# Indirect transfers of GpSimd without a limit on their indices, and row numbers read from the slot table

**Trace summary.** The page is one execution under the profiler, slowest core; times in us unless marked ns, Lnnn a source line. Parts: engine busy times, 40 slices in busy tenths (PEclk is TensorE's granted clock), DMA queues, the critical chain, the costliest instruction groups (busy, mean ns, idle before and its releaser), DMA issues. The chain is left out here.

```text
span 1089.2 us, 21885 instructions
## 1 busy us (share of the span) xinstructions
PE 868.3 (80%) x6472; PEld 580.2 (53%) x6473; DVE 704.8 (65%) x1671; ACT 472.8 (43%) x964; POOL 534.3 (49%) x671
## 2 busy tenths in 40 slices
PE   1598888888888687765999077999999996999970
PEld 0344444444443443255887055777676684769850
DVE  5368877787886556583776454777777854454434
ACT  1046666666667432212665033455555553213320
POOL 0654453545530010207885647777777631077770
PEclk9999999999999795666999577999999998699995
DMA  4700101010000022176999364334445300123337
GB/s 145 253 17 17 41 21 39 20 35 25 20 22 22 10 78 77 39 218 178 330 323 301 98 199 130 92 83 92 87 88 94 61 12 20 58 64 102 99 101 246
DMA packets 93690, 107.78 MB, mean 99 GB/s; under 512 B 22652, under 2 KB 84245, under 8 KB 93269
## 3 DMA queue, kind: packets, MB, share of 16 engines
q1 hardware_dynamic: 67029, 58.93, 17.5%
q0 software_dynamic: 12960, 35.41, 13.4%
q10 hardware_dynamic: 13632, 12.59, 3.4%
HBM read 77.84 MB, written 26.67 MB: 96 GB/s over the span
## 5 line engine op out<-in xcount | busy, mean ns | idle before, releaser
L714 DVE TENSOR_REDUCE a_top<-a_mx 128x2 f32<-128x512 f32 x256 | 170.3, 683 | 46.7 <-PE a_mx L480 45.1
L634 ACT ACTIVATE a_prob<-a_sc 128x512 f32<-128x512 f32 x256 | 151.4, 602 | 101.4 <-PE a_sc L489 100.8
L1936 POOL DMA_INDIRECT b_rows<-d_y,b_ix x128 | 136.4, 1066 | 53.0 <-issue 32.0
L489 PE MATMUL a_sc<-a_qkT 50*128 50x256 bf16 x512 | 95.6, 279 | 15.3 <-DVE a_top L714 13.1
L480 PE MATMUL a_mx<-a_qkT 48*128 48x256 bf16 x512 | 99.1, 287 | 10.8 <-DVE a_qkT L706 8.3
L542 PE MATMUL a_pv<-a_prob,a_va 128*32 128x256 f32 x1024 | 80.3, 398 | 2.5 <-ACT a_prob L634 0.8
L1757 PE MATMUL b_pb<-b_qc,constants 96*128 96x128 f32 x512 | 70.2, 296 | 12.0 <-ACT b_qn L1867 7.2
L356 POOL TENSOR_TENSOR a_ra<-a_qkv,c_cos 128x256 f32<-128x256 f32 x16 | 11.6, 725 | 132.2 <-DVE a_qkv L701 132.2
L1757 PEld LDWEIGHTS b_pb<-b_qc,constants 96*128 96x128 f32 x512 | 64.9, 206 | 16.8 <-ACT b_qn L1867 9.6
L1268 POOL DMA_INDIRECT e_x<-d_xn,e_ids x64 | 67.0, 1046 | 10.8 <-POOL e_ids L1260 10.5
L489 PEld LDWEIGHTS a_sc<-a_qkT 50*128 50x128 bf16 x512 | 30.1, 95 | 70.0 <-DVE a_top L714 25.6
(11 more groups left out here) (318 smaller groups left out, 2083.9 us busy)
## 6 DMA issues: line engine op xcount, KB each, us to landing
e_gu<-in_gu SPq DMA_DIRECT2D x48, 176.0 KB
d_y<-e_y ACTq DMA_DIRECT2D x64, 128.0 KB
e_dn<-in_dn SPq DMA_DIRECT2D x48, 88.0 KB
ahead_gu<-in_gu SPq DMA_DIRECT2D x16, 176.0 KB
ln_x<-in_x SPq DMA_DIRECT2D x4, 512.0 KB, 5.0
a_xn<-x_all SPq DMA_DIRECT2D x16, 128.0 KB
a_cx<-in_ctx SPq DMA_DIRECT2D x16, 128.0 KB, 2.1
constants<-in_wo SPq DMA_DIRECT2D x1, 2048.0 KB
```

The lines of the kernel that those rows point to most:

```text
L489: mm = pe.matmul(sc[h % 2][:, c, :], t[rows, 1, h // 2, c, :], t[rows, 0, h // 2, :, :], start=True, stop=True)
L634: act.activation(prob[h % NPROB][:], sc[h % 2][:], ACT.Exp, scale=float(HD0) ** -0.5).then_inc(exp_done, 1)
L714: dve.tensor_reduce(top[tl.par][:, h // 2, h % 2, :], mx[h % 2][:], AX.X, ALU.max).then_inc(max_done, 1)
L1936: pool.indirect_dma_start(rows[tl.par][:, k, :], None, y_in, bass.IndirectOffsetOnAxis(ap=ix[tl.par][:, k:k + 1], axis=0), bounds_check=NO ...
```

**Timings so far.**

| | before |
|---|---|
| median of 3 runs | 1089.27 us |
| lowest, highest | 1086.0, 1095.93 us |
| profiled execution, its own time | 1090.97 us |
| its span in the trace | 1089.2 us |
| PE, DVE, ACT, POOL busy in the span | 868.3, 704.8, 472.8, 534.3 us |
| granted clock of TensorE, mean | 0.906 |

**Reference program.**

```python
# layer 0: 64 experts, 8 per token, at most 128 rows per expert
buf = jnp.zeros((E, CAP, H), x.dtype).at[flat_e, p].add(x[rows] * valid[:, None])
g = jnp.einsum('ech,ehi->eci', buf, w_gate)
u = jnp.einsum('ech,ehi->eci', buf, w_up)
y = jnp.einsum('eci,eih->ech', jax.nn.silu(g) * u, w_down)
y_tok = y[flat_e, p] * (topk_w.reshape(-1) * valid)[:, None]
return jnp.zeros((n, H), x.dtype).at[rows].add(y_tok)
...
# layer 1: 8 experts, 2 per token
for e in range(E):
    expert_out = jax.nn.silu(xf @ w1[e]) @ w2[e]
    routed = routed + comb[:, e:e + 1] * expert_out
final = (shared + routed).reshape(bs, seq_len, hidden)
...
x = x + jnp.tanh(g_ffn[0]) * _L0_ffn_ref(_layernorm(x, axis=-1), ...)
x = x + jnp.tanh(g_xattn[1]) * _L1_xattn_ref(_layernorm(x, axis=-1), ctx_2048, itok_BxS_0_1023, ...)
x = x + jnp.tanh(g_ffn[1]) * _L1_ffn_ref(_layernorm(x, axis=-1), ...)
```

**Change tried.** The indirect transfers of three stages are written without `bounds_check` and `oob_is_err`. In the layer-0 experts, the copy of the slot column, its tiles and its semaphores go away; the transfer reads its row numbers from the column of `slot_ids` itself, and a plain wait for `turned` stands in place of the counted one.

```diff
@@ experts
-        ids = [sb(f"ids{i}", [P, 1], U32) for i in range(NX)]
...
-        ids_done = gs("e_ids")
...
-        passed = gs("e_pool_passed")
...
-            held = Held(pool, passed)
-
-            def fetch_ids(e):
-                if e.after(NX):
-                    held.wait_ge(x_in[e.par], e.half * 16)
-                pool.tensor_copy(ids[e.par][:], slot_ids[:, bass.ds(e.t, 1)]).then_inc(ids_done, 1)
-
-            def gather(e):
-                if e.before(1):
-                    fetch_ids(e.plus(1))
-                held.wait_ge(ids_done, e.times(1, 1))
-                if e.after(NX):
-                    held.wait_ge(turned, e.times(1, 1 - NX))
-                pool.indirect_dma_start(x[e.par][:], None, xn2, bass.IndirectOffsetOnAxis(ap=ids[e.par][:, 0:1], axis=0),
-                                        bounds_check=T - 1, oob_is_err=False).then_inc(x_in[e.par], 16)
-
-            fetch_ids(expert(0))
+            def gather(e):
                 if e.after(NX):
+                    pool.wait_ge(turned, e.times(1, 1 - NX))
+                pool.indirect_dma_start(x[e.par][:], None, xn2,
+                                        bass.IndirectOffsetOnAxis(ap=slot_ids[:, e.t:e.t + 1], axis=0)
+                                        ).then_inc(x_in[e.par], 16)
+
@@ layer1_attention, gather
                     pool.indirect_dma_start(rows[tl.par][:, k, :], None, y_in,
-                                            bass.IndirectOffsetOnAxis(ap=ix[tl.par][:, k:k + 1], axis=0),
-                                            bounds_check=NONE, oob_is_err=False).then_inc(rows_in[tl.par], 16)
+                                            bass.IndirectOffsetOnAxis(ap=ix[tl.par][:, k:k + 1], axis=0)
+                                            ).then_inc(rows_in[tl.par], 16)
@@ layer1_experts, gather and scatter
                 pool.indirect_dma_start(x[j % NGX][:], None, xn_rows,
-                                        bass.IndirectOffsetOnAxis(ap=from_u[:, j:j + 1], axis=0),
-                                        bounds_check=T - 1, oob_is_err=False).then_inc(x_in[j % NGX], 16)
+                                        bass.IndirectOffsetOnAxis(ap=from_u[:, j:j + 1], axis=0)).then_inc(x_in[j % NGX], 16)
...
                 pool.indirect_dma_start(y_rows, bass.IndirectOffsetOnAxis(ap=to_u[:, j:j + 1], axis=0), y[j % NGY][:],
-                                        None, bounds_check=Y1_ROWS - 1, oob_is_err=False
-                                        ).then_inc(y_sent[j % NGY], 16)
+                                        None).then_inc(y_sent[j % NGY], 16)
```

**Forecast.** The prediction took GpSimd's back-to-back issuing to set the end of the last stage, with TensorE the next limit. Savings of 4.7, 1.0 and 0.5 us sum to 6.2 us off 1089.27, so 1083 us, range 1071 to 1091.

**Outcome.** The edit hardly moved the run time (-0.47%).

The kernel after took 1084.85 us (median of 20 runs, 1080.04 to 1089.09) against 1089.0 us before (20 runs, 1083.61 to 1095.93): a ratio of 0.9953, 95% interval 0.9938 to 0.9968. The medians differ by 4.2 us. The ratio is not the quotient of the medians; it stands for 5.1 us (3.5 to 6.8), and what a whole kernel won or lost is given by it from here on. Its profiled execution took 1081.43 us, with a span of 1079.4 us. That is 9.8 us under the span of before, more than the medians differ, so the spans have to be taken apart by stage before they say anything.

What follows compares the result with a forecast made beforehand.

Steps and rivals of the forecast that it cites:

- The layer-0 experts, forecast 0.5 us: First expert stage: GpSimd's period falls from about 1.38 us only to 1.3, counted as 0.5 us.
- two walls: First expert stage: TensorE 39 us busy in 40 and DMA engines full, so only 0.5 us was counted.
- The last stage, forecast 4.7 us: Last stage: GpSimd sets the end; 0.06 us an issue, between 0.02 and 0.15, times 78 issues saves 4.7 us.
- the register MOVE: Last stage: one 29 ns MOVE ahead of each gather, seen as part of the limit's estimated 0.06 us an issue.
- The forecast's cap: Last stage: TensorE's 1.89 us a tile lets the scatters end at most about 12 us sooner.
- The layer-1 attention, forecast 1.0 us: Layer-1 attention: TensorE stands while the first two tiles of gathers run; sixteen issues save 1.0 us.
- The rival of the forecast: Expert stage: faster gathers crowd weight loads, issue cost unchanged, giving 1094 us; no chance of its own stated.

Runs made afterwards that it cites:

- run 8: Not a follow-up run: the words belong to "it may run 8 experts ahead", which says how far GpSimd may get ahead of TensorE; no time belongs to it.

**Why the total was right and its terms were not.**

The main cause: the kernel became about 5 us faster (medians 1089.0 and 1084.85 us, ratio 0.9953) because GpSimd set the pace in two stages and the change makes its step shorter in both. In the layer-0 experts the stage fell from 108.3 us to 104.6 us in the first trace after and to 103.4 us in a second; in the last stage it fell from 171.6 to 169.1 us in both. Three runs show it. With the copy of the row numbers done twice for each expert, the layer-0 expert stage grew by 12.7 us and the kernel took 12.7 us more (ratio 1.0116). With that copy alone taken away, the stage fell by 5.0 us and the kernel took 4.7 us less (ratio 0.9957, 0.9942 to 0.9972). With the limits taken away in the last stage alone, that stage took 168.9 us and the kernel 3.3 us less (ratio 0.9970, 0.9953 to 0.9986).

The forecast was 6.2 us less, 1083 us in all, as 4.7 us in the last stage, 1.0 in the layer-1 attention and 0.5 in the layer-0 experts. The three stages of the first pair of traces lost 6.0 us, as 2.5, nothing and 3.7. So the total was close by luck: one term was far too small and the other two too large, and the errors cancelled.

**The layer-0 experts, forecast 0.5 us, measured 3.7 us in the first pair of traces.** This is the step that failed. The forecast had GpSimd's step falling from 1.38 to 1.3 us, but took TensorE at 39.00 us busy in 40 and the DMA engines at a share of 1.00 for two walls, and so gave almost nothing for the shorter step. Neither was a wall. After the change TensorE did 412 matmuls in 62 us where it had done 253 in 40, which is 5% more in the same time, and the DMA engines moved 347 GB/s where they had moved 327, at the same share. There are 576 matmul records for 64 experts, 9 an expert, so TensorE took 1.42 us an expert before and 1.35 after. GpSimd's undisturbed step was 1.38 us before, with some longer ones (mean 1.44), just above what TensorE can do. From the first transpose of gathered rows to the last, the 64 experts took 92.6 us before and 88.0 after, 4.6 us less; the stage as a whole won 3.7 because its first rows came 0.9 us later after the slot table (8.1 us, 7.2 before). With the copy alone taken away the step was 1.30 us, with the limits alone taken away 1.33 us, and both runs gave the same 411 matmuls in 62 us and stages of 103.3 and 104.2 us.

So the two halves of the change don't add up in this stage. Whichever comes first takes the gain, about 64 x (1.42 - 1.35) = 4.5 us, and the second is hidden behind TensorE. Side by side on one chip the full change took 1082.32 us and the limits alone 1083.63 us, and the stage 103.4 and 103.5 us. The kernel times alone would leave room for a second gain of one or two us; the stages leave none.

The sign to read was there in the trace of before: TensorE's weight loads waited 13 times for a gather, 15.1 us in all, 9.9 of them for the first three experts and the other 5.2 in ten waits spread over the stage, while GpSimd never waited for TensorE to free a buffer though it may run 8 experts ahead. After, TensorE waits only for the first two gathers, and GpSimd waits 17 times for TensorE:

```profile
POOL e_x L1255 <- PE e_pt L1268: 5.3, 17, 0.4
```

In none of the five traces with a shorter step does TensorE wait for a gather beyond the first three experts. The Trainium skill says on this, on its page "Perfetto Trace Analysis", section "Identifying the Most-Contended Engine", that the busy share of matmuls is a poor measure of how close TensorE is to its limit, and that the share of its peak arithmetic rate and the busy share of its weight loads are to be used instead. The trace agrees on the weight loads: they were busy 34.37 us of 40 before (86%) and 56.47 of 62 after (91%), a rise of 5 points where the matmuls rose from 97.5% to 100%.

**The last stage, forecast 4.7 us, measured 2.5 us.** The mechanism, GpSimd issuing back to back until the end, was right and its size was not. The forecast took 0.06 us off each of 78 issues. The records show less: a gather fell from 1024 to 970 ns in the median and a scatter from 1013 to 988, on average 0.04 us, and the register MOVE that the forecast had counted in took nothing, since the idle 0.30 us between two issues was the same without it. And not all 78 counted. The first 16 gathers come ahead of the first scatter, which waits for TensorE's first result. This is that place in the timeline, before and then after:

```profile
981.07 0.99 POOL L2250 DMA_INDIRECT f_x<-d_xn,f_from_u  x1 [0.30 <-issue]
982.67 1.02 POOL L2256 DMA_INDIRECT d_y<-f_y,f_to_u  x1 [0.61 <-issue]
```

```profile
972.29 0.95 POOL L2237 DMA_INDIRECT f_x<-d_xn,f_from_u  x1 [0.30 <-issue]
975.02 1.00 POOL L2242 DMA_INDIRECT d_y<-f_y,f_to_u  x1 [1.79 <-DVE f_y L2547]
```

The idle time grew by 1.2 us, from 0.61 to 1.79, and took the 0.8 us (16 x 0.05) that the 16 gathers had won. From the first gather to the last scatter the stage needed 101.5 us before (961.5 to 1063.0) and 99.8 after (953.5 to 1053.3), 1.7 us less: from the first scatter to the last the issues won 2.1 us, 0.03 each, and the place above lost 0.4. About 0.5 us more came ahead of the first gather: from the start of the last multiplication of GpSimd before it, 956.1 to 961.5 against 948.6 to 953.5. Why this part became shorter is open; the limit alone taken away in this stage left 4.9 us there too (959.0 to 963.9), and the copy alone taken away left 5.4 (950.3 to 955.7). The forecast's cap, the 12 us that could be won before TensorE sets the end, was not reached and played no part.

**The layer-1 attention, forecast 1.0 us, measured none.** The forecast took 0.06 us off each of the 16 gathers that TensorE waits for. The second combination of gathered rows began 28.2 us after the stage's start before (601.6 to 629.80) and 27.9 after (594.1 to 622.04), so 0.3 us was won there, not 1.0. Three of the first gathers took 1.5 to 2.6 us each in both kernels, 6.1 us together before and 6.4 after, which ate part of the 0.05 us that most of the others won. Over the stage the eight traces lie between 316.0 and 318.7 us with no order by kernel, so 0.3 us can't be seen in it.

**The rival of the forecast** had the faster gathers crowd the weight loads of the layer-0 experts, for 1094 us. It did not come: the stage became shorter in every kernel whose GpSimd step was shorter.

What is left open: in the first measurement the ratio was 0.9953 (0.9938 to 0.9968), in the later one of the same kernel 0.9928 (0.9903 to 0.9953). The intervals just overlap, and the stages of the second trace, 103.4 and 169.1 us, would give 4.9 + 2.5 = 7.4 us. How much of the difference is the chip and how much the scatter of the kernel before was not separated. The stage of the layer-0 experts itself scatters while GpSimd sets its pace: with the limits changed in the last stage alone it took 110.9 us and not 108.3, with a wait of 2.76 us for the last gather at its end. The five traces with a shorter step show no such wait; whether running further ahead is what keeps it away was not tested.

**What to carry to other kernels.**

Where an engine only issues transfers, set its step (busy time plus the fixed idle time, the longer ones counted in) beside the step of the engine that it feeds; when they are within a few per cent, a saving of 0.05 to 0.08 us per issue counts until the other engine takes over, and a second saving in the same place brings nothing more that these runs could measure. Neither a matmul busy share of 97.5% nor a DMA share of 1.00 shows that a stage is at its limit: look at which of the two sides waits for the other, and how often. And before a saving is multiplied by the number of issues, take out those that end in a wait for a first result.

**What the runs showed of the hardware.**

- An indirect transfer of GpSimd without a limit on its indices is booked for 942 ns at the least and 946 in the median, and with one for 994 and 999 ns, back to back in the layer-0 experts (128 rows of 1 KB). That is about 0.05 us for the limit, and it lies in the engine's record. The data landed as before: 2.7 to 3.9 us after issue for the last stage's gathers, in both kernels. The Trainium skill's page "Perfetto Trace Analysis", section "DMA Instruction — SWDGE (GPSIMD)", says that this record ends when the last descriptor has been written and not when the data have moved. The trace agrees: about 0.97 us is booked where the landing takes at least 2.7.
- The idle 0.30 us between two indirect transfers didn't change when the 29 ns MOVE went away. After a copy the idle time was 0.15 to 0.16 us instead, so a copy of 0.19 us between two transfers made the step only 0.08 us longer with limits (1.30 to 1.38 us).
- A DMA share of 1.00 stood beside 327 GB/s before and one of 1.01 beside 347 GB/s after, in the same stage: the share did not show that more could be moved.
- After TensorE had stood 2.76 us for a late gather, its granted clock was 0.52 over the next 3 us, close to the lower level of 1.2 GHz, though it was busy throughout. With the copy doubled it stood 3.69 us; the clock was 0.94 over the next 2 us and 0.60 over the 4 behind them.
